# Final part of a routed expert kernel: VectorE's operations interleaved, results added in place, 26 row blocks of x kept

**Profiler page.** The page is one execution under the profiler, slowest core; times in us unless marked ns, Lnnn a source line. Parts: engine busy times, 40 slices in busy tenths (PEclk is TensorE's granted clock), DMA queues, the critical chain, the costliest instruction groups (busy, mean ns, idle before and its releaser), DMA issues.

```text
span 2629.3 us, 44813 instructions; the slowest of 8 cores (2603.5 to 2629.3 us)
## 1 busy us (share of the span) xinstructions
PE 2454.7 (93%) x17369; PEld 1629.8 (62%) x17369; DVE 566.4 (22%) x1079; ACT 694.5 (26%) x1496; POOL 822.6 (31%) x804
## 2 busy tenths in 40 slices
PE   3359999999999999999999999999999999996887
PEld 2326666666666666666666666666666666663333
DVE  5561111111101111111101101101101101103887
ACT  6402222222222222222222222222222222222443
POOL 0013333333333333333333333333333333213330
PEclk9959999999999999999999999999999999998999
DMA  9957169239627822492385159113941111026993
GB/s 265 218 107 163 50 127 197 59 77 200 124 57 157 185 48 74 106 227 58 69 175 136 33 126 205 37 35 84 201 97 33 37 34 53 25 103 230 311 317 137
DMA packets 147025, 327.24 MB, mean 124 GB/s; under 512 B 82035, under 2 KB 82419, under 8 KB 130052
## 3 DMA queue, kind: packets, MB, share of 16 engines
q0 software_dynamic: 112928, 211.79, 39.0%
q1 hardware_dynamic: 33892, 112.59, 12.2%
HBM read 1428.30 MB, written 68.16 MB: 569 GB/s over the span
## 4 chain that ended last, share of the span: by engine, by line
PE 88%; DVE 5%; DMA 3%; issue 2%; ACT 1%; SPq 0%; DVEq 0%; POOL 0%; ACTq 0%; POOLq 0%
PE P L522 42%; PE Y L539 41%; DMA xbuf<-x 2%; PE Y L571 2%; PE T L503 1%; DVE stats L923 1%; DVE xt L919 1%; DVE xt L915 1%; ACT tln L1079 1%; PE Y L493 1%; DVE stats L650 0%; PE Y L575 0%; PE P L552 0%; SPq L402 0%; DVE stage L758 0%
## 5 line engine op out<-in xcount | busy, mean ns | idle before, releaser
L522 PE MATMUL P<-xT,W 128*128 128x256 bf16 x9984 | 1142.1, 273 | 0.9 <-DVE xT L856 0.9
L539 PE MATMUL Y<-W,hT 128*128 128x512 bf16 x4992 | 1128.2, 379 | 0.0
L522 PEld LDWEIGHTS P<-xT,W 128*128 128x128 bf16 x9984 | 973.8, 98 | 163.5 <-issue 1.2
L326 POOL DMA_INDIRECT W<-wcat,idx_w x532 | 553.4, 1040 | 1352.1 <-PE Y L539 737.1
L1051 ACT ACTIVATE hT<-P,b 128x256 bf16<-128x256 f32 x1248 | 523.0, 470 | 1669.2 <-PE P L522 1669.2
L539 PEld LDWEIGHTS Y<-W,hT 128*128 128x128 bf16 x4992 | 488.3, 98 | 522.8
L856 DVE COPY xT<-T 128x1024 bf16<-128x1024 bf16 x78 | 54.0, 692 | 1301.2 <-PE T L503 1301.2
L865 DVE TENSOR_TENSOR ysb<-Y,b 128x512 f32<-128x512 f32 x156 | 100.5, 685 | 455.5 <-PE Y L539 455.5
L875 DVE COPY W<-stage 128x4096 bf16<-128x4096 bf16 x76 | 92.8, 1222 | 172.6 <-PE Y L539 172.6
L571 PE MATMUL Y<-wqT,tlT 128*128 128x512 bf16 x512 | 124.3, 387 | 0.0
L309 POOL DMA_INDIRECT xg<-ln,idx_x x78 | 75.3, 965 | 79.8 <-issue 79.8
(11 more groups left out here) (145 smaller groups left out, 692.7 us busy)
## 6 DMA issues: line engine op xcount, KB each, us to landing
ys<-ysb SPq DMA_DIRECT2D x78, 512.0 KB, 2.9
xbuf<-x SPq DMA_DIRECT2D x32, 512.0 KB, 15.9
W<-wcat POOLq DMA_DIRECT2D x8, 2048.0 KB, 31.8
xt<-x SPq DMA_DIRECT2D x32, 512.0 KB, 8.6
W<-wcat,idx_w POOLq DMA_INDIRECT x532, 2.1
ln<-lnst SPq DMA_DIRECT2D x8, 1024.0 KB, 27.8
kst<-fk SPq DMA_DIRECT2D x16, 512.0 KB, 5.2
y<-ysb SPq DMA_DIRECT2D x16, 512.0 KB, 7.0
```

Source lines behind the costliest of these rows:

```text
L326: g.indirect_dma_start(W[c][:, half * 4096:(half + 1) * 4096], None, wcat_d, bass.IndirectOffsetOnAxis(ap=whalf(u, c, half), axis=0), boun ...
L522: ins = pe.matmul(P[q % 3][:, fl % 2 * BT:(fl % 2 + 1) * BT], W[c][:, k * CF + fl * 128:k * CF + (fl + 1) * 128], xT[u % 2][:, k * BT:(k + ...
L539: ins = pe.matmul(Y[2 * s + m][:, :], hT[n % 3][:, fj * BT + s * 128:fj * BT + (s + 1) * 128], W[c][:, 4096 + fj * D + m * 512:4096 + fj * ...
```

**Starting point.**

- time, median of 3 runs: 2618.49 us (2617.5 to 2619.21)
- the profiled execution, time / span of its slowest core: 2630.83 us / 2629.3 us
- spans of the 8 cores in it: 2603.5 to 2629.3 us
- PE busy: 2454.7 us (93%)
- DVE busy: 566.4 us (22%)
- ACT busy: 694.5 us (26%)
- POOL busy: 822.6 us (31%)
- mean granted TensorE clock of the cores: 0.981 to 0.984

**Computes.**

```python
# x: 8 x 4096 x 1024; E = 8 experts, TOPK = 2, F = 4096
def _L0_attn_ref(hidden_states, gate_w, w1, b1, w2, b2):
    x = hidden_states.reshape(-1, d)
    routing_weights = jax.nn.softmax(x @ gate_w, axis=1)
    topk_w, selected = jax.lax.top_k(routing_weights, TOPK)
    topk_w = topk_w / topk_w.sum(axis=-1, keepdims=True)
    combine = (jax.nn.one_hot(selected, E) * topk_w[..., None]).sum(axis=1)
    h = jax.nn.gelu(jnp.einsum('td,edf->tef', x, w1) + b1[None])
    y = jnp.einsum('tef,efd->ted', h, w2) + b2[None]
    return jnp.einsum('ted,te->td', y, combine)

def _L0_ffn_ref(x, kernel, bias, a, b):
    w = simulate_quantize_int4(kernel)          # 1024 x 1024
    return x @ w + bias + (x @ a) @ b           # rank 16

x = x + _L0_attn_ref(_layernorm(x), gate_w, w1, b1, w2, b2)
x = x + _L0_ffn_ref(_layernorm(x), kernel, bias, a, b)
```

**Change tried.** The additions of a block are split in `t_first` and `t_second`, the statistics stand in `t_stats`, and VectorE's order in an iteration becomes: first addition of block i+1, scale of block i, output half 0 of block i-2, second addition of block i+1, output half 1 of block i-2, statistics of block i+1. The output is added in place into the block of x and stored from there; the four output tiles are gone. 26 blocks of x have a buffer of their own (in tiles that are no longer used: the weight stage, gather, bias and transpose buffers, and the former output tiles); 9 are loaded at the start of the last unit, 15 during it, 2 after the last unit's stores. Blocks 26 to 31 are loaded into the buffers of blocks 0 to 5, two blocks behind, once the store of the block has landed.

```diff
-NX = 14
+NX = 26
-        xt = [put(f"xt{i}", D, F32, 16 + 4 * i) for i in range(NX)]
+        xt = [put(f"xt{i}", D, F32, 16 + 4 * (i - 7))[:, :] for i in range(7, 21)]
-        ot = [ysb[0][:, :], ysb[1][:, :], xT[0][:, :].bitcast(F32), xT[1][:, :].bitcast(F32)]
+        last = (NU - 1) % 2
+        xt = ([stage[:, 2 * D * i:2 * D * (i + 1)].bitcast(F32) for i in range(4)]
+              + [xg[i][:, :].bitcast(F32) for i in range(2)] + [kst[:, :]]
+              + [b12[1 - last][:, 0:D], xT[1 - last][:, :].bitcast(F32)] + xt
+              + [xT[last][:, :].bitcast(F32), ysb[0][:, :], ysb[1][:, :]])
 # sync_program, in the last unit
+                    for h in range(2):
+                        y.wait_ge(stage_done[h], u)
+                    y.wait_ge(xtr_done, 2 * NU)
+                    y.wait_ge(kst_done, 16)
+                    for i in range(9):
+                        y.dma_start(xt[i], x_d[i * 128:(i + 1) * 128, :]).then_inc(xt_in[i], 16)
                     y.wait_ge(wq_out, 16 * 8)
                     y.wait_ge(p2_done, 32 * u + 4)
                     y.dma_start(wqT[:, :], wq_d).then_inc(wq_in, 16)
-                    for i in range(NX):
-                        if i % 4 == 0:
-                            y.wait_ge(p2_done, 32 * u + 4 * (2 + i // 4))
-                        y.dma_start(xt[i][:, :], x_d[i * 128:(i + 1) * 128, :]).then_inc(xt_in[i], 16)
+                    for i in range(9, 23):
+                        if i % 4 == 1:
+                            y.wait_ge(p2_done, 32 * u + 4 * (i // 4))
+                        y.dma_start(xt[i], x_d[i * 128:(i + 1) * 128, :]).then_inc(xt_in[i], 16)
+                    y.wait_ge(p1_done, 32 * NU)
+                    y.dma_start(xt[23], x_d[23 * 128:24 * 128, :]).then_inc(xt_in[23], 16)
...
+            for s in range(2):
+                y.wait_ge(ys_out[s], 16 * NU)
+                y.dma_start(xt[24 + s], x_d[(24 + s) * 128:(25 + s) * 128, :]).then_inc(xt_in[24 + s], 16)
             for i in range(NSB):
                 y.wait_ge(out_done, 2 * (i + 1))
-                y.dma_start(y_d[i * 128:(i + 1) * 128, :], ot[i % 4]).then_inc(y_out[i % 4], 16)
-                if i + NX < NSB:
-                    y.dma_start(xt[i % NX][:, :], x_d[(i + NX) * 128:(i + NX + 1) * 128, :]
-                                ).then_inc(xt_in[i % NX], 16)
+                y.dma_start(y_d[i * 128:(i + 1) * 128, :], xt[i % NX]).then_inc(y_out[i % 4], 16)
+                j = i - 2
+                if 0 <= j and j + NX < NSB:
+                    y.wait_ge(y_out[j % 4], 16 * (j // 4 + 1))
+                    y.dma_start(xt[j], x_d[(j + NX) * 128:(j + NX + 1) * 128, :]).then_inc(xt_in[j], 16)
 # vector_program
-            def t_sum(i):
-                k, r, m = i % NX, i % NT, i % 2
+            def t_first(i):
+                k, r = i % NX, i % NT
                 v.wait_ge(xt_in[k], 16 * (i // NX + 1))
                 v.wait_ge(ya_in[r], 16 * (i // NT + 1))
-                own.sig(v.scalar_tensor_tensor(xt[k][:, :], ya[r][:, :], wgt[0][:, i:i + 1], xt[k][:, :],
-                                               ALU.mult, ALU.add))
-                own.wait()
+                own.sig(v.scalar_tensor_tensor(xt[k], ya[r][:, :], wgt[0][:, i:i + 1], xt[k], ALU.mult, ALU.add))
+            def t_second(i):
+                k, r = i % NX, i % NT
                 v.wait_ge(yb_in[r], 16 * (i // NT + 1))
-                own.sig(v.scalar_tensor_tensor(xt[k][:, :], yb[r][:, :], wgt[1][:, i:i + 1], xt[k][:, :],
-                                               ALU.mult, ALU.add))
+                own.wait()
+                own.sig(v.scalar_tensor_tensor(xt[k], yb[r][:, :], wgt[1][:, i:i + 1], xt[k], ALU.mult, ALU.add))
+            def t_stats(i):
+                k, m = i % NX, i % 2
                 own.wait()
                 for h in range(2):
                     own.sig(v.bn_stats(stats[:, m * 48 + h * 6:m * 48 + h * 6 + 6], xt[k][:, h * 512:(h + 1) * 512]))
...
             def t_out(i, m):
-                k, o, q = i % NX, i % 4, 2 * i + m
-                if i >= 4:
-                    v.wait_ge(y_out[o], 16 * (i // 4))
+                k, q = i % NX, 2 * i + m
                 v.wait_ge(ffn_done, q + 1)
-                v.tensor_tensor(ot[o][:, m * 512:(m + 1) * 512], Y[q % 4][:, :],
+                v.tensor_tensor(xt[k][:, m * 512:(m + 1) * 512], Y[q % 4][:, :],
                                 xt[k][:, m * 512:(m + 1) * 512], ALU.add).then_inc(out_done, 1)
...
-            t_sum(0)
+            t_first(0)
+            t_second(0)
+            t_stats(0)
             for i in range(NSB + 2):
-                if i >= 2:
-                    t_out(i - 2, 0)
+                if i + 1 < NSB:
+                    t_first(i + 1)
                 if i < NSB:
                     t_scale(i)
                 if i >= 2:
+                    t_out(i - 2, 0)
+                if i + 1 < NSB:
+                    t_second(i + 1)
+                if i >= 2:
                     t_out(i - 2, 1)
                 if i + 1 < NSB:
-                    t_sum(i + 1)
+                    t_stats(i + 1)
```

More of the change, by code:

```diff
@@ L909, in quantise @@
                     v.engine_nop().then_inc(wqp_done, 1)
-            def t_sum(i):
-                k, r, m = i % NX, i % NT, i % 2
+            def t_first(i):
+                k, r = i % NX, i % NT
                 v.wait_ge(xt_in[k], 16 * (i // NX + 1))
                 v.wait_ge(ya_in[r], 16 * (i // NT + 1))
-                own.sig(v.scalar_tensor_tensor(xt[k][:, :], ya[r][:, :], wgt[0][:, i:i + 1], xt[k][:, :],
-                                               ALU.mult, ALU.add))
+                own.sig(v.scalar_tensor_tensor(xt[k], ya[r][:, :], wgt[0][:, i:i + 1], xt[k], ALU.mult, ALU.add))
+            def t_second(i):
+                k, r = i % NX, i % NT
+                v.wait_ge(yb_in[r], 16 * (i // NT + 1))
                 own.wait()
-                v.wait_ge(yb_in[r], 16 * (i // NT + 1))
-                own.sig(v.scalar_tensor_tensor(xt[k][:, :], yb[r][:, :], wgt[1][:, i:i + 1], xt[k][:, :],
-                                               ALU.mult, ALU.add))
+                own.sig(v.scalar_tensor_tensor(xt[k], yb[r][:, :], wgt[1][:, i:i + 1], xt[k], ALU.mult, ALU.add))
+            def t_stats(i):
+                k, m = i % NX, i % 2
                 own.wait()
@@ L1078, in scalar_program @@
                     s.wait_ge(ttr_done, i - 1)
-                s.activation(tln[i % 2][:, :], xt[i % NX][:, :], AF.Identity, bias=nmr[i % 2][:, 0:1],
+                s.activation(tln[i % 2][:, :], xt[i % NX], AF.Identity, bias=nmr[i % 2][:, 0:1],
                              scale=rstd[i % 2][:, 0:1]).then_inc(tln_done, 1)
```

**Estimate beforehand.** The prediction took VectorE's own work to bound the final part at 5.5 to 5.6 us a block. 22 us gained less about 2 us at the start gave 20 us, hence 2599 us, range 2590 to 2611.

**After the run.** The kernel now needs 1.3% less time.

The kernel took 2584.06 us (2581.4 to 2586.69) after the change and 2618.85 us (2617.5 to 2620.46) beside it before: 34.8 us less, ratio 0.9869, interval 0.9849 to 0.989.

A forecast was written before the change was run, and what follows sets the result against it.

The forecast's parts named there:

- The mechanism: Final part: VectorE's order, not its load, sets the 6.42 us block; the new order fills its waits until its work binds.
- the size of the gain per block: Final part: 0.85 us given back for each of about 26 blocks, 22 us.
- the new period: Final part: a block takes 5.5 to 5.6 us after the change, bound by VectorE's own work.
- The old period: Final part before the change: 6.42 us a block, from first addition to the first addition two blocks later, 12.83 us.
- The first blocks: First four to six blocks of the final part: TensorE's granted clock is 0.73 on average, so little gain there.
- The later start: Start of the final part: two loads of x beside the first gathers, about 2 us lost.
- the transfers allow the new pace: Final part: without the reload a block moves 1.57 MB, 286 GB/s at 5.5 us; only six early blocks carry a reload.
- The case against the change: Final part: gathers get half of 325 GB/s, 64 take 207 us, VectorE waits, kernel 2622 us; chance of slower 0.04.
- a loss to denser traffic: Final part: some loss to denser transfers is likely, keeping the gain near 20 us rather than 25.

**Why the time fell by more than was predicted.**

The main cause is VectorE's order. In the final part a block took VectorE 6.42 us in regular stretches and 6.59 us on average after the first four blocks (core 5), of which its operations need 5.1 us when they follow each other closely; the rest were waits for the root, for TensorE and for its own last result. With the operations of three blocks interleaved these waits are filled, and the period is 5.29 us. The order alone, with all buffers as they were, took 2596 and 2599 us against a median of 2616 us. The kept blocks alone, in the old order, took 2610 to 2617 us: nothing. Both together gave 34.8 us, more than the sum (about 18 and 0), since at 5.29 us a block the reloads that go with the old 14 buffers no longer fit.

Point by point:

- The mechanism was right. The forecast was that VectorE's order and not its load set the pace, that the new order would hide the waits, and that VectorE's own work would then be the limit. The timeline shows one wait of 0.17 us left in a block, and with seven of eight small matmuls taken from TensorE the period stayed at 5.28 to 5.29 us while TensorE paused.
- The step that failed is the size of the gain per block. It was put at 0.85 us for each of about 26 blocks, 22 us; it was 1.28 us on core 5, for 27 steps and much the same for the first four, and so the time came out below the range of 2590 to 2611 us. Of the missing 0.43 us, 0.26 us lie in the new period and 0.17 us in the old one. The new period was put at 5.5 to 5.6 us and was 5.29 us. I had divided VectorE's busy time among the blocks: 25.17 us of 30 at 6.42 us a block are 5.4 us. The same work is 28.60 to 28.97 us of 30 at 5.29 us a block afterwards, 5.0 to 5.1 us. Where an operation has to be waited for, its last 0.08 us count as busy; where the next one follows, they lie under it. The Trainium skill (Perfetto Trace Analysis, the part on DVE and Act instructions) says that the reported end is the acknowledgement of the write, while the next instruction may begin once the engine has finished executing; the 1.20 us from start to start of a 1.28 us addition agree with that. The busy time of an engine that waits often is therefore more than its period can become.
- The old period was read from one clean stretch. On core 5 the 27 steps after the first four took 178.0 us, 6.59 us each, not 6.42 us. Two blocks, of 8.18 and 8.04 us, make 3.4 us of the 4.6 us of difference. In the first of them TensorE had paused, its granted clock was 0.79 on average from 2496 to 2504 us, so for a part of that time at the lower of its two levels, 1.2 GHz, and eight matmuls of 512 columns took 3.53 us instead of 1.89 us, which VectorE then waited for. These are TensorE's and VectorE's rows in the timeline of the kernel before, core 5:

```profile
2496.39 0.61 PE L552 MATMUL P<-identb_sb,tln 128*128 128x128 bf16 x8 [1.55 <-ACT tln L1079]
2496.84 3.53 PE L571 MATMUL Y<-wqT,tlT 128*128 128x512 bf16 x8
...
2500.80 0.69 DVE L942 TENSOR_TENSOR ysb<-Y,xt 128x512 f32<-128x512 f32 x1 [0.91 <-PE Y L575]
```

  After the change TensorE has no pause, and the same core's granted clock is 1.00 in every window from 2400 to 2550 us. The filled pauses thus pay a second time, about 3.4 us on this core. The Trainium skill (TensorE: Matmul & The Clock Gate, the part on a second failure mode) describes such a fall of the clock from frequent short idle times between groups of matmuls. The trace agrees in kind: from 2420 us on, TensorE on core 5 paused 0.95 to 2.5 us once in nearly every block, and the clock fell after two of these pauses, of 1.55 and 2.2 us, while after the others it stayed at 1.00.
- The first blocks were thought to gain little, since TensorE's clock is low there. On core 5 they gained as much as the others: the first four steps took 21.8 us instead of 27.3 us. VectorE begins three blocks ahead of TensorE's first product, and the first three steps took 4.3 to 4.7 us each. On the two cores with the long pause of ScalarE (29.8 and 31.4 us for the four steps) this gain was lost.
- The later start was sized right: about 2 us forecast, 12.0 instead of 9.9 us from the last unit's last matmul to the first addition. With the two loads of x moved behind block 8 it was 9.8 us, but later waits for gathers gave part of that back, and the ratio was the same within its interval (0.9863 and 0.9869).
- The forecast said that the transfers allow the new pace. That held, but by less than it made it seem. Their share stayed 0.98 to 1.00 at 301 to 332 GB/s (core 5, stretches of 30 us) until the last gathers were issued. The part moves 104 blocks of 0.52 MB, 54.5 MB, which take 170 us at 320 GB/s, and VectorE's 32 blocks take 169 us. With 18 blocks reloaded it is 59.8 MB and 187 us, and then the volume limits: the new order with 14 blocks kept took 2596 and 2599 us and waited 17.7 us on one core for its output tiles. With the output added in place, so that no tile is waited for, it took 2593 and 2595 us and waited 14.8 us on one core for gathers instead; against the kernel before on the same chip that is 18 to 19 us of gain either way. With 22 blocks kept and the tiles back the ratio was 0.9896 (0.9861 to 0.9932), near the 0.9869 of the whole change. So it is the loads of x moved into the last unit (10 of the 18, 5.2 MB, in the change; 8 with 22 blocks kept) that let the pace last, and adding in place matters mainly for the buffers that it frees.
- The case against the change, gathers held to half of the rate, did not come. VectorE waited for no gather in the middle of the part on seven cores; core 6 waited 2.7 us. The forecast had kept its gain near 20 us rather than 25 for a loss to denser traffic; these 2.7 us are all that the traces show of it.

In sum for core 5: 27 steps of 1.28 us are 34.7 us, the first four 5.5 us, less 1.8 us at the start and 1.1 us at the end, 37.3 us. The kernel's time fell by 34.8 us. In the profiled execution after the change two cores lost more than the others to a pause of ScalarE at the start, and one of them ended last: core 3 had a span of 2583.8 us, core 5 of 2566.2 us. What that pause is stays open. In each profiled execution two to four cores, all of one die, stood 4.7 us or longer, also before the change, and with or without the two loads beside the first gathers.

**What to carry to other kernels.**

When no engine is full, lay out the order of the engine that sets the pace: put an independent operation of another block between any two where the second needs the first, or needs another engine's answer to it. Size the new period by the steps from start to start of operations that follow each other without a wait, not by the busy share. Then sum the bytes of the stage against the new pace: a transfer load that cost nothing at the old pace becomes the limit at the new one, and moving reads into an earlier stage that has room was worth nothing in the old order (ratio 0.9991) and some 15 us in the new one (34.8 us gained, against 18 to 19 us with 14 blocks kept, each beside the kernel before on its own chip).

**What the runs showed of the hardware.**

- Before the change, on core 5, a pause of TensorE of 1.55 us, after pauses of 0.95 to 1.55 us in the blocks of 6.4 us ahead of it, was followed by eight matmuls at the lower clock, 3.53 us; not every such pause was followed by a fall (the same core had one of 1.55 us at 2457.5 us, and the eight matmuls behind it took 1.89 us). After the change, with TensorE busy all the time, the clock stayed at 1.00 for 150 us.
- With the 16 engines busy 0.98 to 1.00, a core moved 296 to 338 GB/s in stretches of 30 us, whatever the mix of gathers, loads and stores. What changed was the time to landing: on core 5, stores of 512 KB took about 10 us before the change and 23 us with the new order and all reloads, at the same 320 GB/s. The Trainium skill (DMA: Bandwidth & Descriptors, Specifications) gives about 358 GB/s as the share of one core in its HBM; no such stretch here reached it.
- ScalarE stood up to 11.8 us at the start of the part on two to four cores of one die, released by something that the profile calls remote and doesn't name. Core 3 after the change:

```profile
2397.40 1.24 ACT L1107 ACTIVATE tln<-stage,nmr,rstd 128x1024 bf16<-128x1024 f32 x1 [0.36 <-issue]
2410.47 0.27 ACT L1097 ACTIVATE rT<-P 16x128 bf16<-16x128 f32 x1 [11.83 <-remote]
```
